# Decoder layer, chunked recurrence: the history units of a leaf placed one step earlier, all ahead of the first cross product

**Trace summary.** One profiled execution on the slowest core, in us unless ns is written; L12 is line 12 of the kernel. 1 busy time (PEld: TensorE's weight loads), 2 busy tenths in 40 slices (PEclk: granted clock), 3 DMA queues, 4 the chain that ended last, 5 costly groups with the idle time before them and its releaser, 6 DMA issues. The chain is left out here.

```text
span 2561.1 us, 40464 instructions
## 1 busy us (share of the span) xinstructions
PE 2007.7 (78%) x12402; PEld 1368.8 (53%) x12402; DVE 1776.5 (69%) x4427; ACT 1174.8 (46%) x2737; POOL 944.5 (37%) x969
## 2 busy tenths in 40 slices
PE   7999999999477777666665654476999948899994
PEld 4444444444355555554544543354788833566763
DVE  4888888887678778777876866666656517774444
ACT  2655666565356656555554533453333210323442
POOL 1444444444433223322222212211444436345774
PEclk8999999999688887877777776787999979899996
DMA  2666666666457889999999998974322251107985
GB/s 85 129 122 128 127 123 123 127 128 120 104 135 197 212 219 244 240 233 259 287 284 278 298 268 250 288 205 156 99 66 74 87 204 33 57 26 234 315 216 147
DMA packets 641632, 443.55 MB, mean 173 GB/s; under 512 B 294997, under 2 KB 594981, under 8 KB 636197
## 3 DMA queue, kind: packets, MB, share of 16 engines
q1 hardware_dynamic: 526536, 271.03, 41.1%
q0 software_dynamic: 40672, 128.75, 19.2%
q10 hardware_dynamic: 74240, 41.58, 5.7%
HBM read 238.76 MB, written 194.04 MB: 169 GB/s over the span
## 5 line engine op out<-in xcount | busy, mean ns | idle before, releaser
L996 ACT ACTIVATE p_diag_o<-p_ident,p_gd 128x128 f32<-128x128 f32 x1152 | 360.9, 389 | 328.4 <-PE p_ps_o L949 309.0
L398 DVE SCALAR_TENSOR_TENSOR p_y<-p_ps_proj,p_w,p_y 128x508 f32<-128x508 f32 (+2 forms) x576 | 416.1, 741 | 113.9 <-ACT p_y L310 100.4
L949 PE MATMUL p_ps_o<-p_ws,p_diag_o 128*128 128x128 f32 x1792 | 326.5, 345 | 143.7 <-ACT p_diag_o L996 68.0
L949 PEld LDWEIGHTS p_ps_o<-p_ws,p_diag_o 128*128 128x128 f32 x1792 | 291.0, 247 | 202.1 <-ACT p_diag_o L996 75.2
L243 PE MATMUL p_ps_proj<-p_x,p_w 128*128 128x512 f32 x768 | 342.9, 596 | 2.7 <-ACT p_beta_t L301 2.7
L908 PE MATMUL p_ps_z<-p_turned,p_gcol 112*32 112x128 f32 x3584 | 148.8, 307 | 226.8 <-DMA p_turned<-history 226.8
L206 POOL TENSOR_TENSOR p_kq<-p_y,p_sig 128x512 f32<-128x512 f32 x128 | 162.2, 1270 | 357.3 <-ACT p_sig L321 356.4
L908 PEld LDWEIGHTS p_ps_z<-p_turned,p_gcol 112*32 112x32 f32 x3584 | 101.0, 121 | 285.3 <-DMA p_turned<-history 244.6
L631 DVE SCALAR_TENSOR_TENSOR p_zo<-p_ws,p_gd,p_zo 128x128 f32<-128x128 f32 x768 | 240.0, 347 | 3.5
L243 PEld LDWEIGHTS p_ps_proj<-p_x,p_w 128*128 128x128 f32 x768 | 142.1, 192 | 158.0 <-issue 155.0
L775 POOL DMA_DIRECT2D p_near_t<-gram x128 | 67.0, 548 | 317.1 <-PE p_ps_x L933 314.3
(11 more groups left out here) (263 smaller groups left out, 3837.2 us busy)
## 6 DMA issues: line engine op xcount, KB each, us to landing
p_w<-in_wguT SPq DMA_DIRECT2D x64, 480.0 KB
history_sums<-p_sums ACTq DMA_DIRECT2D x112, 256.0 KB, 6.2
p_zo<-history_sums POOLq DMA_DIRECT2D x28, 1024.0 KB, 11.4
history<-p_hist SPq DMA_DIRECT2D x9, 2048.0 KB, 12.5
history<-p_late SPq DMA_DIRECT2D x9, 2048.0 KB, 13.5
decays<-p_dec SPq DMA_DIRECT2D x64, 256.0 KB, 2.3
beta_v<-p_bv SPq DMA_DIRECT2D x64, 256.0 KB, 2.5
gram<-p_gram SPq DMA_DIRECT2D x64, 256.0 KB, 3.7
```

The costliest lines, as they stand in the source:

```text
L398: nc.vector.scalar_tensor_tensor(out=yv[:, :, s:], in0=pv[:, :, 0:T - s], scalar=par[j % 2][:, kind, TAPS - 1 - s:TAPS - s], in1=yv[:, :, ...
L949: nc.tensor.matmul(ps_o[s // 4 % 2][:, s % 4, :], diag_o[p // DO % NDO][:, p % DO, :], rows[:, r, :], start=(s % 4 == 0 and r == 0), stop= ...
L996: last = nc.scalar.activation(diag_o[n % NDO][:, p % DO, :], ident[:], ACT.Copy, scale=gd[g][:, r, s:s + 1])
```

**Starting point.**

- time, median of 3 runs: 2566.19 us (2550.21 to 2579.52)
- profiled execution: time, span: 2562.71 us, 2561.1 us
- mean granted clock of TensorE: 0.871
- PE busy: 2007.7 us (78%)
- DVE busy: 1776.5 us (69%)
- ACT busy: 1174.8 us (46%)
- POOL busy: 944.5 us (37%)
- history units run: 727.5 to 1704.7 us of the span
- one history unit (16 matmuls): 0.64 us, in a row of them 0.51 us

**Computes.**

```python
def step(St, inp):
    kt, qt, vt, at, bt = inp
    Sk = jnp.einsum('bhij,bhj->bhi', St, kt)
    err = Sk - vt
    Sn = at[..., None] * St - (bt[..., None] * err)[..., None] * kt[:, :, None, :]
    ot = jnp.einsum('bhij,bhj->bhi', Sn, qt)
    return (Sn, ot)
```

**Patch.** Of the sixteen history units, 0, 0, 1, 2, 2, 2, 3, 3 followed steps 0 to 7, and three followed the second cross product. Now 0, 1, 2, 2, 2, 3, 3, 3 follow steps 0 to 7, and none is left. ScalarE's copies of the sums (`batch_row`) go by the same tuple. Nothing else is changed: the loads have the same order and the same 4 buffers.

```diff
@@ -464,7 +464,7 @@
     CONSTS = 5
     BLANK_O = CONSTS + 1
     CLEARED = BLANK_O + 2 * NTURN + 1
-    UNITS_AFTER = (0, 0, 1, 2, 2, 2, 3, 3)
+    UNITS_AFTER = (0, 1, 2, 2, 2, 3, 3, 3)
     UNITS_NEAR = UNITS - sum(UNITS_AFTER)
     with ExitStack() as ctx:
         m = Pool(nc, ctx)
```

**Effect.** Slower: a run takes 1.0% more time than it did.

The changed kernel takes 2586.62 us (median of 19 runs, 2578.77 to 2597.73), the kernel before, in runs beside it, 2565.03 us (19 runs, 2544.89 to 2588.42). The ratio is 1.0101, 95% interval 1.0083 to 1.0118: slower by 1%. All ratios here are estimated from the fast runs alone of both kernels (slow are those over 1.5% above the fastest of their kernel), and aren't exactly the quotients of the medians. The profiled execution took 2584.7 us, with a span of 2583.1 us and a mean granted clock of 0.874, where the kernel before had 0.871.

What follows compares the result with a forecast made beforehand. It took VectorE's wait for the first cross product as the bound: 42 us for 28 leaves, some 10 us of stalls, less about 20 us of sums and 12 us of prefetch, +20 us: 2586 us, range 2545 to 2625.

Steps and rivals of the forecast that it cites:

- The number of leaves: Count of leaves with history units by which the added time per leaf was multiplied: 28 leaves x 1.5 us = 42 us.
- The price of a leaf: Middle leaf, TensorE ahead of the first cross product: three more units lie on VectorE's path and add about 1.5 us.
- About 1.5 us if their data have landed, more if not: Middle leaf: what units 13 to 15 add ahead of the first cross product, depending on whether their loads have arrived.
- The price per late leaf: Late leaves: a unit comes every 2.4 us, at the pace of its loads, so three more could cost up to 7 us.
- The stalls of VectorE for its row buffers: VectorE waiting for TensorE to read a row buffer, 79.8 us over 7: some grow about 3 us, some 10 us added.
- The sums' wait: VectorE's wait for a leaf's history sums, 21.6 us over 10: sums leave earlier, which returns about 20 us.
- The way to the other side: Sums' wait vanishes, prefetch halves the 79.8 us of stalls, product hardly later: about 2530 us; faster by over 1% had 0.16.
- The prefetch: Late leaves: a later product is mostly paid back by earlier prefetching for the next leaf, 12 us less.
- busy nearly all the time: The state claimed for the DMA engines in the late leaves, as ground for the prefetch paying back a later product.

Runs made afterwards that it cites:

- run 10: Not a label, but part of "a run 10 us above the median": the profiled run of the kernel before with only the first thirteen units one step earlier, 2583.76 us.

**Why the prediction was right in its sum and wrong in its terms.**

The forecast was 2586 us with a range of 2545 to 2625 us, and the kernel took 2586.62 us, 1.01% more than before. The near agreement is partly luck: several terms were off and cancelled.

**The main cause, as the runs show it.** The first cross product, for which VectorE waits in every leaf, now stands behind all sixteen history units instead of thirteen. VectorE's wait for it grew from 127.2 to 191.0 us over the 14 leaves with units (leaves 1 to 14, counted from 0). The change has two parts. With only the first thirteen units moved one step earlier the kernel took 1.0026 times as long as before (0.9989 to 1.0062), which is no clear difference; with the three last units put ahead as well, 1.0101 (1.0083 to 1.0118). With these three alone put ahead, and nothing else moved, it took 1.0143 (1.0063 to 1.0224). So the three units are the part that costs net. The forecast named this path.

The shift isn't without effect: it delays the product in the early leaves (1 to 10) as well (41.5 us into leaves 1 to 3 by itself, 35.3 us before, 41.8 us with both) and makes the late ones (11 to 14) shorter, by 13.5 us. In the trace of that kernel leaves 1 to 10 were 44.3 us longer than before, and with both parts 51.6 us; that trace is of a run 10 us above the median of its kernel, so the 44.3 us is likely too large.

**The number of leaves was wrong.** The sum took 28 leaves with units; there are 14. The chunks (8) times the groups (2) give 16 leaves, and the waits of VectorE were listed 14 times, which should have shown it.

**The price of a leaf was wrong by as much in the other direction.** 1.5 us each was TensorE's time for three units in a row, and for these units it fits: what they cost on top of the shift, 0.75% or about 19 us, is 1.4 us in each of 14 leaves, and in the changed kernel TensorE waited only 3.2 us in all 14 leaves for their loads. But in leaves 1 to 10 a leaf grew by 51.6 / 10 = 5.2 us, as the product came 5.9 us later. The sum had no term for the rest: the first thirteen units, one step earlier, waited 2.5 us more a leaf for their loads, since matmuls on the leaf's own rows (row products, `own_rows`) that had filled these waits now came behind them, and the units ran more often at the lower clock. So 28 x 1.5 = 42 us stood for a loss that was 51.6 us, from other factors.

"About 1.5 us if their data have landed, more if not" was right as a condition: with the three units alone put ahead their data had not landed, TensorE waited 51.7 us for them over the 14 leaves, and the kernel lost 1.43%.

**The price per late leaf had the wrong sign in effect.** Up to 7 us more was feared there, at 2.4 us a unit. That pace was misread: between the two units three apart TensorE also did 1.83 us of row products, so it was not that of the loads alone. In leaves 11 to 14 the product came earlier into the leaf, 51.4 instead of 56.9 us, since the first unit did: 13.9 instead of 27.0 us.

**The stalls of VectorE for its row buffers.** The forecast had them grow by some 10 us net of what hides. They did multiply, from 7 to 21, and in leaves 1 to 7 there are 17.6 us of them where there were none; but the total fell from 79.8 to 52.1 us, as the long ones in the late leaves shrank from 69.4 to 28.7 us. A kernel with units 0 to 2 alone moved has 20 stalls, 94.9 us, and took 0.9955 of the time before (0.9918 to 0.9992). That part of them hides in the wait for the product was right.

**The sums' wait** was to give back about 20 of its 21.6 us and gave 12.9 us: the forecast was right in direction, and half as large again as what was measured.

**The way to the other side** was put at about 2530 us. Its two terms, 21.6 us of sums and half of 79.8 us of stalls, take the 2566 us to about 2505 us; 2530 us needs some 25 us of other loss that it didn't name. Neither came: the stalls fell by 27.7 us, the sums' wait by 12.9 us, and the wait for the product grew by more than both.

**The prefetch** was to give 12 us; leaves 11 to 14 got 25.7 us shorter, stalls and sums included. How it comes about is seen on SyncE, which issues all these transfers in order. The kernel before, end of leaf 13 (leaf 14 starts at 1635.92 us): the stores of the scaled history, then the loads for the next leaf's units.

```profile
1608.33 22.04 SPq L873 DMA_DIRECT2D history<-p_late  x3
...
1630.41 15.41 SPq L863 DMA_DIRECT2D p_gcol<-gram  x1
...
1635.92 0.23 DVE L659 COPY p_pp<-p_dec 128x128 f32<-128x128 f32 x1 [2.36 <-DMA p_zo<-history_sums]
1647.80 0.32 SPq L868 DMA_DIRECT2D p_turned<-history  x1
...
1667.91 1.08 PE L908 MATMUL p_ps_z<-p_turned,p_gcol 112*32 112x128 f32 x16 [25.96 <-DMA p_turned<-history]
```

The same stretch after (leaf 14 starts at 1669.75 us):

```profile
1633.65 18.68 SPq L873 DMA_DIRECT2D history<-p_late  x3
...
1652.38 12.09 SPq L863 DMA_DIRECT2D p_gcol<-gram  x1
...
1669.75 0.23 DVE L659 COPY p_pp<-p_dec 128x128 f32<-128x128 f32 x1 [2.12 <-DMA p_zo<-history_sums]
1671.29 0.32 SPq L868 DMA_DIRECT2D p_turned<-history  x1
...
1685.79 1.08 PE L908 MATMUL p_ps_z<-p_turned,p_gcol 112*32 112x128 f32 x16 [10.44 <-DMA p_turned<-history]
```

Before, the stores began 27.6 us ahead of the next leaf, and the row loads (L868) were issued 11.9 us into it; after, the stores began 36.1 us ahead and the loads came 1.5 us into it. The first unit started 32.0 us into leaf 14 before, 16.0 us after. The row loads are issued only once the three stores have landed: SyncE sat idle for that, 2.0 us before and 6.8 us after, right ahead of the first of them, so an earlier start of the stores brings an earlier start of the loads. The stores stand in SyncE's order behind the loads of units 14 and 15, and these wait for the buffers of units 10 and 11. Units 10 and 11 moved alone, which frees these buffers a step sooner, made leaves 11 to 14 14.7 us shorter. With the three last units alone put ahead they were 12.7 us shorter, and their stores began 36.7 us ahead of leaf 14: the later product holds back the leaf's end, and the stores and loads that don't wait for it get ahead. That a later product is mostly paid back by earlier prefetching was thus right in direction for the late leaves, where more than all of it came back.

The late leaves before left the DMA engines idle for a while. Leaf 13, windows of 10 us: busy time of each engine, then granted clock, DMA share, GB/s.

```profile
1557.00:1567.00 10.00, 0.00 (x0) 0.00 (x0) 3.03 (x10) 0.00 (x0) 4.13 (x8) 0.50 1.02 285
1567.00:1577.00 10.00, 1.20 (x17) 0.78 (x18) 0.00 (x0) 0.00 (x0) 0.00 (x0) 0.50 0.72 144
1577.00:1587.00 10.00, 9.27 (x100) 6.85 (x100) 7.77 (x23) 6.02 (x18) 0.67 (x2) 0.76 0.65 180
```

VectorE does nothing for 10 us there and the DMA share falls to 0.72 and 0.65, so "busy nearly all the time" hid room. Over that leaf (1547 to 1636 us) the share was 0.94; in the changed kernel's leaf 13 (1590 to 1670 us) it was 1.06.

**The clock has a part in it, which the forecast left out.** TensorE sat idle for 25.96 us ahead of the first unit of leaf 14 before and for 10.44 us after, at a granted clock of 0.50 (1.2 GHz); both times the unit took 1.08 us instead of 0.64 us. The number of units that took over 0.9 us rose from 45 to 86 of 224, and the time of all from 148.8 to 169.5 us. In leaves 2 and 3 the clock was 0.83 before and 0.80 after, in leaf 13 0.69 and 0.75. In the whole kernel it was 0.871 and 0.874, so the mean hides this. No run holds the clock fixed, so how much of the 1.0% it is stays open. The Trainium skill, page "TensorE: Matmul & The Clock Gate", section "HAM oscillation — how this bites in real kernels", says that waits for DMA between short bursts of matmuls can put the array back to its slow clock, so that each burst starts slow. By that rule, the trace agrees for these two waits; but with the three units alone put ahead, one took 0.64 us behind a wait of 3.51 us.

**What stays open.** With the shift alone the product came 6 us later in leaves 1 to 3. One leaf of that trace shows where: the last unit ahead of it ended 2.0 us later, and 4.4 us of row products that had run ahead of the last three units came behind them. Moved alone, units 0 to 2 gave 2.3 us, 3 and 4 gave 1.4 us, 10 and 11 gave 0.9 us; units 5 to 9 and unit 12 weren't moved alone, so how the 6 us divide isn't shown by runs. Of the late gain it is open how much is the earlier stores and how much the load on the DMA engines: with units 10 and 11 alone moved the stores began 33.7 us ahead of leaf 14, nearly as early as with the whole change, but the first unit came 24.4 us into it.

**What to carry to other kernels.**

Work put ahead of an operation on the critical path delays it by its busy time if its data are there, and by when its data arrive if they are not. The same three units were waited for 51.7 us when they followed the others at once, and 3.2 us when the row products of a step stood between. So look up the arrival of the last filler, keep other work in front of the ones that are still on their way, and leave as many fillers behind the critical operation as the next use allows. Count the repetitions of a stage from the times column of the waits before multiplying a price by them. In a kernel whose stages drift from engine-bound to DMA-bound, one placement has opposite effects in the two, so a constant schedule should be judged stage by stage.

**What was not expected of the hardware.**

It was not expected for how long three large stores can occupy the engine that issues them. Before, VectorE had made all that they store by 1605.4 us, and still their issue lasted from 1608.33 us for 22.04 us, and that of the next load 15.41 us more. After it was 18.68 us, with some waiting for VectorE in it, and 12.09 us. The row loads of the next leaf come behind all of it in SyncE's order, but the issue isn't what held them last: they also wait until the stores have landed, for which SyncE still sat idle 2.0 us before and 6.8 us after. The Trainium skill, page "DMA: Bandwidth & Descriptors", section "Rules for kernel authors", advises to issue a DMA early and to wait on its semaphore late. The late leaves agree: with the row loads issued 1.5 instead of 11.9 us into the leaf, the first unit started 16.0 instead of 32.0 us into it.
